# Feed and constant order, two value tiles, buffers and copies of the second expert product, and doubled opening products

## The edit

- Opening: the feeds are issued further ahead at each step, and five constant loads move from behind feed 16 to behind feed 30.
- Attention: the last two value tiles are computed after the first scores instead of before; x is loaded after the last weight sum instead of after V.
- Second product: four residual buffers in WC instead of two in CB; three to five homes for the second output half instead of two; the first half is normalized on GpSimd instead of VectorE; the last copy of a round from j = 3 on goes to VectorE behind the statistics; for j = 1 and 2 VectorE takes two copies instead of four.
- The inner values are stored by batch of rows (b) first, so that batches used up can serve as output homes.
- In every unit the four products with m = 0 are issued twice, the first of them into the same PSUM place, which the second starts anew.

```diff
-    feed_to(13)
+    feed_to(15)
     am_done = evacuate(list(product(AM, wq, wk, 0, 0)))
-    feed_to(22)
-    GP.wait(fed[16])
-    d_bo = dma(GP, "bo", BO, bout_d)
-    (and d_cb, d_id, d_fb, d_gl)
+    feed_to(23)
     am_done += evacuate(list(product(AM, wq, wk, 0, 1)))
-    feed_to(26)
+    feed_to(27)
...
-    feed_to(28)
+    feed_to(35)
+    GP.wait(fed[30])
+    d_bo = dma(GP, "bo", BO, bout_d)
+    (and d_cb, d_id, d_fb, d_gl)
     w2_done = evacuate(list(product(W2, wv, wo, 16, 0)))
-    feed_to(34)
+    feed_to(42)
     w2_done += evacuate(list(product(W2, wv, wo, 16, 1)))
-    feed_to(40)
...
-    for t in range(NT):
+    def values(t, bank_of):
...
-            feed_to(40 + 2 * (t + 1))
+            feed_to(min(42 + 2 * (t + 1), 64))
...
+    for t in range(NT - 2):
+        values(t, lambda h: (t * 2 + h + 2) % 8)
...
-            SP.wait(xr_free[i - 3] if i >= 3 else v_T)
+            SP.wait(xr_free[i - 3] if i >= 3 else t_co)
...
     half_bias(0)
     exponent(0)
     turn(0)
+    for t in (NT - 2, NT - 1):
+        t_co_used, v_T = values(t, lambda h: 4 + (t * 2 + h) % 4)
...
-            dst = A[:, INN + pr * 256:INN + (pr + 1) * 256].rearrange("p (b g i) -> p g b i", g=2, b=4)
+            dst = A[:, INN:INN + 8192].rearrange("p (b r g i) -> p r g b i", b=4, r=32, g=2)[:, pr]
...
+                    if m == 0:
+                        mm(PS[64 * h:64 * h + 64, (b0 + r) * 512:(b0 + r) * 512 + 256],
+                           A[lo:hi, INN + b * 2048 + pr * 64:INN + b * 2048 + (pr + 1) * 64],
+                           V[lo:hi, pr * 1024 + dq * 256:pr * 1024 + (dq + 1) * 256], True, True)
                     done = mm(PS[64 * h:64 * h + 64, (b0 + r) * 512 + m * 256:(b0 + r) * 512 + (m + 1) * 256],
-                              A[lo:hi, INN + pr * 256 + b * 64:INN + pr * 256 + (b + 1) * 64],
+                              A[lo:hi, INN + b * 2048 + pr * 64:INN + b * 2048 + (pr + 1) * 64],
...
-        return CB[:, (m % 2) * 512:(m % 2 + 1) * 512]
+        return WC[:].bitcast(BF16)[:, (m % 4) * 512:(m % 4 + 1) * 512]
...
-            second = WC[:, (m % 2) * 512:(m % 2 + 1) * 512]
-            C.wait(sh_tok[t // 4], y_dma[last_second[m % 2]] if last_second[m % 2] else c_tok[NT - 1])
+            if b == 0:
+                place_y = i % 3
+            else:
+                place_y = homes_taken[0] % 5
+                homes_taken[0] += 1
+            second = homes[place_y]
+            C.wait(sh_tok[t // 4], home_used[place_y])
...
-            VE.wait(sh_tok[t // 4], po_tok[m - 8])
-            first_tok[m] = ve(ts, first, first, BN[:, o:o + 1], BN[:, RS + i:RS + i + 1], ALU.subtract, ALU.mult)
+            GP.wait(sh_tok[t // 4], po_tok[m - 8])
+            first_tok[m] = GP.mark(lambda e, f=first, o=o, i=i: e.tensor_scalar(
+                f, f, BN[:, o:o + 1], BN[:, RS + i:RS + i + 1], ALU.subtract, ALU.mult))
...
-            product2_out(j, k, VE if j < 3 and k % 2 == 0 else C)
+            if j < 3 or k < 7:
+                    product2_out(j, k, VE if (j == 0 and k % 2 == 0) or (0 < j < 3 and k in (4, 6)) else C)
...
             for i in range(4):
                 stats2((j - 3) * 4 + i)
+            product2_out(j, 7, VE)
```

More of the change, by code:

```diff
@@ L264, in build_nc @@
     bank_free[0], bank_free[1], bank_free[2] = t_ub, t_wcs, t_wcs
-    feed_to(28)
+    feed_to(35)
+    GP.wait(fed[30])
+    d_bo = dma(GP, "bo", BO, bout_d)
+    d_cb = dma(GP, "cb", CB[:], ctrl_d)
+    d_id = dma(GP, "id", IDT[:], ident_d)
+    d_fb = dma(GP, "fb", FBT[:], fbias_d)
+    d_gl = dma(GP, "gl", GLM[:], glmask_d)
     w2_done = evacuate(list(product(W2, wv, wo, 16, 0)))
-    feed_to(34)
+    feed_to(42)
     w2_done += evacuate(list(product(W2, wv, wo, 16, 1)))
-    feed_to(40)
     T.wait(bank_free[0], bank_free[1])
@@ L278, in build_nc @@
     bank_free[0], bank_free[1] = t_co2, t_co2
-    T.wait(*w2_done)
-    for t in range(NT):
+    def values(t, bank_of):
         if t % 8 == 0:
@@ L290, in build_nc @@
         for h in range(2):
-            bk = (t * 2 + h) % 8
+            bk = bank_of(h)
             T.wait(bank_free[bk])
@@ L296, in build_nc @@
                           c == 0, c == NC - 1, mark=(c == NC - 1))
-            VE.wait(done, t_wc)
+            VE.wait(done, t_co2)
             bank_free[bk] = ve(tt, V[:, t * 1024 + h * 512:t * 1024 + (h + 1) * 512],
                                bank(bk), CO[:, h * 512:(h + 1) * 512], ALU.add)
-    v_done = t_co_used = bank_free[7]
-    v_T = done
+        return bank_free[bk], done
+    T.wait(*w2_done)
+    for t in range(NT - 2):
+        values(t, lambda h: (t * 2 + h + 2) % 8)
     cast_tok = [None, None]
@@ L385, in row_const @@
         VE.wait(x_land[i], t_wcs, c_tok[i - 1] if i >= 1 else None)
-        c_tok[i] = ve(stt, SCR, XV(i), 1.0, WC[:], ALU.mult, ALU.mult, accum_out=sm(i, 5))
+        c_tok[i] = ve(stt, SCR if i else A[:, PT + 2048:PT + 3072], XV(i), 1.0, WC[:], ALU.mult, ALU.mult, accum_out=sm(i, 5))
     def half_bias(n):
@@ L415, in context @@
         i, h = n // 2, n % 2
+        if n == 0:
+            T.wait(t_co_used)
         for kt in range(16):
@@ L701, in hrv @@
             return A[:, INP[0] + (m - 52) * 512:INP[0] + (m - 51) * 512]
-        return CB[:, (m % 2) * 512:(m % 2 + 1) * 512]
+        return WC[:].bitcast(BF16)[:, (m % 4) * 512:(m % 4 + 1) * 512]
     def load_hr(m, q=SP):
         b, i, half, t = place(m)
-        q.wait(lgm_tok[NT - 1], sw_tok[14] if m >= 52 else co_tok[m - 2] if m >= 2 else None)
-        hr_ld[m] = dma(q, "hr%d" % (m % 2 if m < 52 else m - 50), hrv(m), hsp_d[t * 128:(t + 1) * 128, half * 512:(half + 1) * 512])
+        q.wait(c_tok[NT - 1], sw_tok[14] if m >= 52 else co_tok[m - 4] if m >= 4 else None)
+        hr_ld[m] = dma(q, "hr%d" % (m % 4 if m < 52 else m - 48), hrv(m), hsp_d[t * 128:(t + 1) * 128, half * 512:(half + 1) * 512])
     def combine(m):
@@ L718, in combine @@
         co_tok[m] = done
-        if m + 2 < 52:
-            load_hr(m + 2)
+        if m + 4 < 52:
+            load_hr(m + 4)
     def combine_last(m, part):
@@ L828, in finish2 @@
             o = MV + i * 2
-            second = WC[:, (m % 2) * 512:(m % 2 + 1) * 512]
-            C.wait(sh_tok[t // 4], y_dma[last_second[m % 2]] if last_second[m % 2] else c_tok[NT - 1])
-            last_second[m % 2] = m
+            if b == 0:
[5 more added lines that the diff above has]
+            C.wait(sh_tok[t // 4], home_used[place_y])
+            C.wait(lgm_tok[NT - 1], s_tok[3, 7], s_tok[7, 7] if b else None)
             po_tok[m] = act(second, bank(bk), AF.Identity, scale=BN[:, RS + i:RS + i + 1], bias=BN[:, SH + i:SH + i + 1])
             SP.wait(po_tok[m])
-            y_dma[m] = dma(SP, "yb%d" % (m % 2), y_d[t * 128:(t + 1) * 128, 512:1024], second)
-            VE.wait(sh_tok[t // 4], po_tok[m - 8])
-            first_tok[m] = ve(ts, first, first, BN[:, o:o + 1], BN[:, RS + i:RS + i + 1], ALU.subtract, ALU.mult)
+            y_dma[m] = home_used[place_y] = dma(SP, "yb%d" % (place_y + 20), y_d[t * 128:(t + 1) * 128, 512:1024], second)
+            GP.wait(sh_tok[t // 4], po_tok[m - 8])
+            first_tok[m] = GP.mark(lambda e, f=first, o=o, i=i: e.tensor_scalar(
+                f, f, BN[:, o:o + 1], BN[:, RS + i:RS + i + 1], ALU.subtract, ALU.mult))
             GP.wait(first_tok[m])
@@ L839, in finish2 @@
         bank_free[bk] = po_tok[m]
-    last_second = [None, None]
-    SP.wait(v_T)
-    d_tie[0] = dma(SP, "tie", LGF[:, 128:264], tie_d)
+    homes = [A[:, INN + k * 1024:INN + (k + 1) * 1024].bitcast(F32) for k in (0, 1)]
+    homes += [CB[:].bitcast(F32)]
+    homes += [A[:, INN + k * 1024:INN + (k + 1) * 1024].bitcast(F32) for k in (2, 3)]
+    home_used = [None] * 5
+    homes_taken = [0]
     for i in range(3):
         load_x(i)
-    T.wait(t_ub, v_done)
+    T.wait(t_ub)
+    C.wait(t_co, t_ub)
     q_block(0)
@@ L856, in build_nc @@
     turn(0)
+    for t in (NT - 2, NT - 1):
+        t_co_used, v_T = values(t, lambda h: 4 + (t * 2 + h) % 4)
+    SP.wait(v_T)
+    d_tie[0] = dma(SP, "tie", LGF[:, 128:264], tie_d)
     for n in range(NH + 2):
@@ L955, in build_nc @@
             rectify(u // 8 - 1)
-    load_hr(0)
-    load_hr(1)
+    for m in range(4):
+        load_hr(m)
     product2(0, 0)
```

## The computation

```python
q, k, v = split(x @ W_qkv + b_qkv)
x = layernorm(x + softmax(q @ k.T / 32) @ v @ W_out + b_out)
# experts: rows in groups of 16 (t); e: 16 experts, s: 4 sets, f: 64 inner columns
logits = einsum('btd,des->btes', grouped, controller) + tie
perm   = (logits == max over t)
sel    = einsum('btd,btes->besd', grouped, perm)
inner  = relu(einsum('besd,esdf->besf', sel, f1) + bias)     # first product
inter  = einsum('besf,esfd->besd', inner, f2)                # second product
x = layernorm(x + einsum('besd,btes->btd', inter, perm))
```

## Where the time went without the edit

| what | value |
|---|---|
| median of 3 runs | 1575.06 us (1574.24 to 1579.04) |
| profiled execution, its own time | 1574.03 us |
| its span, slowest of 8 cores | 1572.5 us (the cores: 1563.3 to 1572.5) |
| TensorE (PE) busy | 1427.1 us, 91% |
| VectorE (DVE) busy | 769.0 us, 49% |
| ScalarE (ACT) busy | 495.6 us, 32% |
| GpSimd (POOL) busy | 108.2 us, 7% |
| mean granted clock, core 4 | 0.943 |
| TensorE's longest idle stretch from 12 us to 100 us | 5.37 us, it ended at 51.73 us |

### Its profile

The page is one execution under the profiler, slowest core; times in us unless marked ns, Lnnn a source line. Parts: engine busy times, 40 slices in busy tenths (PEclk is TensorE's granted clock), DMA queues, the critical chain, the costliest instruction groups (busy, mean ns, idle before and its releaser), DMA issues.

```text
span 1572.5 us, 24374 instructions; the slowest of 8 cores (1563.3 to 1572.5 us)
## 1 busy us (share of the span) xinstructions
PE 1427.1 (91%) x8592; PEld 675.7 (43%) x8720; DVE 769.0 (49%) x1491; ACT 495.6 (32%) x834; POOL 108.2 (7%) x181
## 2 busy tenths in 40 slices
PE   6799989999999999999999999999999799856773
PEld 2344434444444444444444444444444477621220
DVE  2244424524544453552552454455365366787774
ACT  3331011121221122122212122112212267778894
POOL 0000000000000000000000000000010132001112
PEclk9999999999999999999999999999999899975566
DMA  9782023635463462544464455344143765214435
GB/s 282 233 269 101 0 54 56 108 67 88 88 108 75 81 106 55 108 80 75 87 108 74 81 110 92 68 88 94 44 90 55 199 220 180 69 31 151 155 117 185
DMA packets 222807, 170.30 MB, mean 108 GB/s; under 512 B 175296, under 2 KB 190288, under 8 KB 221664
## 3 DMA queue, kind: packets, MB, share of 16 engines
q1 hardware_dynamic: 214416, 132.75, 35.3%
q0 software_dynamic: 8128, 35.98, 11.3%
q10 hardware_dynamic: 144, 0.01, 0.0%
HBM read 118.62 MB, written 41.94 MB: 102 GB/s over the span
## 4 chain that ended last, share of the span: by engine, by line
PE 80%; DMA 7%; ACT 5%; issue 4%; DVE 3%; SPq 0%; POOL 0%; DVEq 0%; another core or an unknown queue 0%; ACTq 0%; POOLq 0%
PE ps L128 80%; ACT arenaA L137 4%; DMA arenaA<-arenaA 2%; DMA ctrlb<-hsp 2%; DMA vw<-wvt 1%; DMA vw<-wqt 1%; DVE arenaA L142 1%; DMA xT<-hsp 1%; DMA y<-wcrow 1%; DMA bcols<-bcol 0%; DVE bnbuf L148 0%; DVE small L143 0%; DVE xT L689 0%; DVE small L146 0%; SPq L124 0%
## 5 line engine op out<-in xcount | busy, mean ns | idle before, releaser
L128 PE MATMUL ps<-xT,arenaA 128*128 128x512 bf16 x2507 | 563.1, 381 | 15.4 <-ACT arenaA L137 11.8
L128 PE MATMUL ps<-vw,arenaA 128*128 128x512 bf16 (+1 forms) x3028 | 516.8, 374 | 42.3 <-ACT arenaA L137 25.4
L128 PEld LDWEIGHTS ps<-xT,arenaA 128*128 128x128 bf16 x2560 | 247.3, 98 | 309.0 <-issue 21.0
L128 PEld LDWEIGHTS ps<-vw,arenaA 128*128 128x128 bf16 (+1 forms) x3072 | 226.1, 107 | 322.9 <-issue 81.0
L137 ACT ACTIVATE arenaA<-ps,small 128x1024 bf16<-128x1024 f32 x128 | 141.4, 1109 | 518.8 <-DVE small L144 518.8
L146 DVE TENSOR_REDUCE small<-ps 128x1 f32<-128x512 f32 x256 | 175.7, 686 | 247.3 <-PE ps L128 247.0
L137 ACT ACTIVATE arenaA<-ps 128x512 bf16<-128x512 f32 (+2 forms) x312 | 217.0, 769 | 87.6 <-PE ps L128 85.7
L128 PE MATMUL ps<-arenaA,xT 128*128 128x128 bf16 (+1 forms) x1526 | 190.0, 276 | 14.8 <-ACT arenaA L137 8.1
L145 DVE SCALAR_TENSOR_TENSOR arenaA<-ps,small,arenaA 128x1024 f32<-128x1024 f32 x64 | 82.1, 1283 | 188.0 <-PE ps L134 140.2
L128 PEld LDWEIGHTS ps<-arenaA,xT 128*128 128x128 bf16 x1536 | 111.3, 99 | 93.6 <-issue 28.9
L142 DVE CAST arenaA<-ps 128x512 bf16<-128x512 f32 (+1 forms) x136 | 94.9, 733 | 68.3 <-PE ps L128 67.5
(11 more groups left out here) (64 smaller groups left out, 573.6 us busy)
## 6 DMA issues: line engine op xcount, KB each, us to landing
vw<-xt SPq DMA_DIRECT2D x32, 512.0 KB, 9.8
arenaA<-x SPq DMA_DIRECT2D x32, 512.0 KB, 7.2
f1b<-f POOLq DMA_DIRECT2D x32, 256.0 KB, 6.3
hsp<-arenaA POOLq DMA_DIRECT2D x32, 256.0 KB, 4.0
f2b<-f POOLq DMA_DIRECT2D x32, 256.0 KB, 6.2
arenaA<-f1b SPq DMA_DIRECT2D x32, 256.0 KB, 3.3
vw<-f2b SPq DMA_DIRECT2D x8, 1024.0 KB, 5.8
y<-arenaA POOLq DMA_DIRECT2D x32, 256.0 KB, 3.3
```

The lines of the kernel that those rows point to most:

```text
L128: fn = lambda e, o=out, l=lhsT, r=rhs, a=first, z=last, k=kw: e.matmul(o, l, r, start=a, stop=z, **k)
```

## Forecast, written ahead of the run

The prediction took ScalarE to set the pace of the second expert product from round 4 on, and VectorE in the rounds before. Gains of 17 + 6 + 4 + 2 = 29 us gave 1546 us, range 1530 to 1562.

## Timing with the edit

The kernel now needs 1.6% less time.

| what | before | after |
|---|---|---|
| median of the runs side by side | 1576.45 us (1574.24 to 1579.04, 4 runs) | 1551.99 us (1551.42 to 1552.19, 4 runs) |
| ratio, 95% interval | | 0.9844 (0.9826 to 0.9861) |
| profiled execution, its time | 1574.03 us | 1551.93 us |
| its span, slowest core | 1572.5 us (core 4) | 1550.4 us (core 5) |
| mean granted clock, range of the cores | 0.941 to 0.948 | 0.966 to 0.973 |

A forecast was written before the change was run, and what follows sets the result against it.

The forecast's parts named there:

- the front: Before the first context product: value tiles with the earlier x load 4 us, the opening 2 us.
- the three rounds ahead of the twelve: Second product, rounds before ScalarE sets the pace: VectorE is the limit; fewer copies there save about 2 us each, 6 us.
- The 17 us of the rounds: Second product from round 4 on: a round falls from 12.4 to 11.0 us, 17 us over twelve rounds.
- The half of the reason that named the waits for buffers: Second product: ScalarE waits 9.1 us for output buffers, TensorE 7.5 for residual pieces; deeper buffers remove most of both.
- The other half: Twelve rounds: ScalarE works 11.2 us of each; one copy in eight given to VectorE saves it 1.04 us a round.
- eight copies at 1.041 us: Part of ScalarE's 11.2 us a round in the second product, beside two output copies of 0.78 and two of about 0.65.
- The passes moved to GpSimd: Second product: VectorE has room for the copy from ScalarE once its normalizing passes go to GpSimd; no separate gain given.
- The doubled products, zero: All units: doubling adds four to eight products; a higher granted clock part of the time and filled idle time give zero net.
- The 27 us of more work: Doubled products at an unchanged clock: 70 ns each, 0.28 us a unit, 27 us over 96 units.
- The value tiles: Start of attention: two value tiles fill TensorE's idle time before the first exponents; 4 us with the earlier x load.
- the 3.46 us wait: Start of attention: TensorE idles 3.46 us for the first exponents, which two value tiles now fill.
- The opening: Start of the kernel: it idles 5.37 us once for the table; moving constants out of its transfers gives 2 us, a judgement.

## Afterwards

### Why the prediction was right, and which of its steps were not

The prediction was 1546 us, 29 us of gain as 17 + 6 + 4 + 2; measured were 1551.99 us, 24.5 us of gain. The time lies in the range, and the total is nearer than its terms deserve, which is luck: the front was mis-sized by half, two reasons within the rounds were wrong, the gain of the three rounds ahead of the twelve was taken at double or nearly so, and a loss of 7 us at the end was not seen.

**The main cause.** The kernels with single parts taken back have the 160 transposing DMAs as plain copies, which left the time of the kernel before where it was (0.999). Two parts carry the gain. One is the buffering of the second product's rounds: the twelve rounds with output went from 138.6 to 122.1 us (medians over the cores). With two residual buffers instead of four, all else as changed, TensorE waited 16.6 us for residual pieces on the slowest core, where it waited for none with four, the rounds were back at 137.7 us and the kernel at 0.992 of the time before; with two buffers for the second output half instead of three to five they took 130.7 us and the kernel 0.988; the whole change gave 0.983 in the same form. The other is the front, up to the first context product: alone it took 13.0 us off (1574.28 to 1561.31 us), 11.4 of them in its own stretches. The end gave 7.1 us back (33.5 to 40.6 us).

**The 17 us of the rounds.** 16.5 us were measured (13.7 between the two kernels with plain copies). The prediction took a round from 12.4 to 11.0 us; measured on the slowest cores it went from 11.6 to 10.4. The 12.4 came of dividing a window of 149 us by twelve rounds whose 96 copies all lie within 139.7 us. Both ends were too high by nearly the same, so the difference fits by luck. The half of the reason that named the waits for buffers was right. The other half was wrong: it put ScalarE's work at 11.2 us a round and had the copy moved to VectorE bring 1.04 of the 1.4 us a round. With that copy back on ScalarE the rounds took 121.0 us, no longer than with it on VectorE (124.4), and the kernel 0.9814 of the time before (0.9827 with it on VectorE). The step that failed is the sum "eight copies at 1.041 us": it counts each copy's full length, while consecutive activations overlap. In the trace of the kernel before one copy started at 1471.01 us with 1.03 us of length and the next activation at 1471.92, and pairs of copies show 1.92 to 1.94 us for two. By stretch, ScalarE was busy only 121.05 us in the twelve rounds before, 10.1 a round, and idle 18.7 us. The room was in idle time, not in the list: with the buffers and all eight copies ScalarE is 98% busy and a round takes 10.1 us. With one copy on VectorE instead, TensorE waited 9.2 us less for ScalarE and 11.9 us for VectorE, for which it hadn't waited. The Trainium skill says in "ScalarE: Activation LUTs", in the section "What ACT_TABLE_LOAD costs", that back-to-back activations overlap by about 93 ns; by that rule two copies of 1.03 us take an estimated 1.97 us, and the trace agrees within 0.05 us (1.92 to 1.94 us).

**The passes moved to GpSimd.** The prediction said that VectorE would have the room for the copy once the passes that normalize the first output half had left it. VectorE never lacked it: with the passes back, it was busy 113.7 of 125.2 us, and the rounds took 125.6 us against 124.4, which is within their noise. On GpSimd a pass took 2.07 us, where VectorE had needed 0.53. The Trainium skill's "GPSIMD Engine Reference", section "Engine selection", calls an elementwise operation with one input on GpSimd roughly line rate; here it took 3.9 times VectorE's time, and the measurement decides.

**The end, not foreseen.** GpSimd also issues the last residual loads. They stood behind passes and stores of 3.3 us a pair, and TensorE waited 8.8 us for them, so the end grew by 7.1 us (8.2 between the slowest cores). With the passes back on VectorE it was 34.6 us instead of 40.3, and with the last eight loads alone on SyncE 36.7 us. The step that failed is that work was moved to an engine as if its idle time were free, without asking what else stands in its queue.

**The three rounds ahead of the twelve, 6 us.** The prediction gave fewer copies on VectorE 2 us in each. VectorE was the limit, as said (busy 22.65 of 25.31 us), but of the three steps from VectorE's first transpose (one a round) to its fourth only the first became shorter: it went from 8.86 to 6.86 us, while the second stayed (6.84 to 6.86) and the third didn't shrink (9.7 to 10.1, medians over the cores). The stretch gained 1.5 us; with the 1.4 us of the long stretch before it, 3 us against 6, or 4.5 us between the two kernels with plain copies. "About 2 us in each of three rounds" was not read from the order of the calls.

**The doubled products, zero.** The prediction let a higher granted clock pay for four of the eight products of each unit being issued twice. That was right as a sum, and nearly in its reason. With them taken out again the kernel took 0.5 us more (1550.25 against 1549.75 us), and the granted clock in the rounds fell from 0.83 to 0.75. The 27 us of more work that the prediction counted at an unchanged clock were 5.0 us of busy time. Neither TensorE's extra work nor its higher clock shows in the rounds' length (122.3 and 123.8 us); it was busy 77% of them with the doubled products and 74% without. The larger part of the clock's rise came without them: it was 0.58 to 0.62 in the same rounds of the kernel before and 0.75 in the changed one without doubling. The Trainium skill's "TensorE: Matmul & The Clock Gate", section "Part 1: The HAM clock gate", lets the clock follow how busy TensorE has been, between 1.2 and 2.4 GHz; the trace agrees in direction (0.75 and 0.83). What the clock does to the time is another matter, and only the run told it.

**The front, 6 us.** It brought 13.0 us alone. The value tiles were mis-sized: they were given 4 us with the earlier x load, and from the first value product to the first context product 145.5 us became 139.2, so 6.3 us (medians over the cores). The prediction counted the 3.46 us wait. Most of the rest is the 32 products behind it: they took 8.40 to 8.75 us on seven cores and 9.95 on the slowest, at a mean granted clock of 0.69 there, instead of 7.07 at 1.00, so the idle stretch cost its length and 1.3 to 2.9 us more. A wait of 0.94 us ahead of the first scores went too. The opening was given 2 us by judgement; it brought 4.6 to 5.9 us, shown as a whole; which of the deeper feeds and the moved constants brings it wasn't tried.

### What to carry to other kernels

Read an engine's need from its busy time over a stretch, not from a count times a mean length, and look at its idle time first: a copy moved off ScalarE brought nothing, while the rounds were 17 us shorter (138.1 to 121.0) with that copy left in place and ScalarE's idle time down from 21.5 to 2.5 us. Take the length of a round from two events of the same kind, not from a window that holds more than the rounds. Two small rings in one loop each hold it back alone: with the residual ring short the rounds lost all of their gain again, with the output ring short almost half. Before work goes to an idle engine, list what that engine issues later: here passes of 2.07 us stood ahead of the last twelve loads, and 7 us went at the end; and count an idle stretch of TensorE with the slower products behind it.

### What the runs showed of the hardware that was not expected

A normalizing pass with two column operands over 128x512 fp32 took 2072 ns on GpSimd and 532 ns on VectorE. Behind 3.45 to 3.46 us of idle time TensorE needed 8.40 to 8.75 us on seven cores and 9.95 us on the eighth for 32 products of 128x512, against 7.07 us without the gap. Behind 0.93 us of idle time it needed 7.07 us too. Doubling four of eight small products raised the granted clock from 0.75 to 0.83, and 38% more products in these rounds took 5.5% more busy time. Replacing 160 transposing DMAs by plain copies left the time where it was, as far as the interval tells (ratio 0.999, 0.9949 to 1.003).
